# First feed-forward stage: output products that wait row by row, swapped output banks, and a low rank product one row later

### What does this kernel compute?

```python
def _L0_ffn_ref(x, fast_b, w_fc, w_proj, u, v, gate):   # x: layer norm of (8, 512, 512)
    h = _bitlinear(x, w_fc) + gate * (x @ v.T @ fast_b.T @ u.T)   # hidden 2048, rank 16
    r = jnp.maximum(h, 0.0)
    return _bitlinear(r * r, w_proj)
...
x = x + _L0_ffn_ref(_layernorm(x, axis=-1), L0_ffn_fast_b, ...)
```

### What was edited?

The first output tile waits for `sq_lo` of each inner row just ahead of that row's two products, instead of for all 16 rows. The output tiles go to banks 7, 6, 7, 6 instead of 6, 7, 6, 7, with the semaphores to match. The low rank product of inner row m is issued after the eight products of row m + 1, and that of the last row directly behind that of the row before it.

```diff
-            outs = [(f"out{t}", f"o{t % 2}") for t in range(NT)]
+            outs = [(f"out{t}", f"o{1 - t % 2}") for t in range(NT)]
             z = [("z", "o1")]
...
+                def low_rank(part, b, m):
+                    if m == 0:
+                        plan.wait_evacuated(pe, part, b, "z")
+                    pe.matmul(psum[:, 2 + m % 4, :], w["u"][:, m * P:(m + 1) * P], zs, start=False, stop=True)\
+                        .then_inc(plan.computed[f"f{m % 4}"], 1)
...
                         for n in range(2 * KC):
                             pe.matmul(bank, w["fcT"][:, n % KC, m * P:(m + 1) * P], xT[:, n // KC, n % KC, :],
                                       start=(n == 0), stop=False)
-                        if m == 0:
-                            plan.wait_evacuated(pe, part, b, "z")
-                        pe.matmul(bank, w["u"][:, m * P:(m + 1) * P], zs, start=False, stop=True)\
-                            .then_inc(plan.computed[f"f{m % 4}"], 1)
+                        if m >= 1:
+                            low_rank(part, b, m - 1)
+                    low_rank(part, b, MH - 1)
                     for t in range(NT):
                         if part == "body" and t < 2:
                             turn(part, b, b + 1, t)
                         plan.wait_free(pe, part, b, f"out{t}")
-                        if t == 0:
-                            pe.wait_ge(sq_lo, START + (b + 1) * MH)
                         for m in range(MH):
+                            if t == 0:
+                                pe.wait_ge(sq_lo, START + b * MH + m + 1)
                             for i in range(2):
-                                last = pe.matmul(psum[:, 6 + t % 2, :], h[:, i, m, t * P:(t + 1) * P],
+                                last = pe.matmul(psum[:, 7 - t % 2, :], h[:, i, m, t * P:(t + 1) * P],
                                                  w["projT"][:, m, :], start=(m == 0 and i == 0),
                                                  stop=(m == MH - 1 and i == 1))
-                        last.then_inc(plan.computed[f"o{t % 2}"], 1)
+                        last.then_inc(plan.computed[f"o{1 - t % 2}"], 1)
...
-                        dve.tensor_tensor(tmp[:, t, :], psum[:, 6 + t % 2, :], w["out_scale"], ALU.mult)\
-                            .then_inc(plan.evacuated[f"o{t % 2}"], 1)
+                        dve.tensor_tensor(tmp[:, t, :], psum[:, 7 - t % 2, :], w["out_scale"], ALU.mult)\
+                            .then_inc(plan.evacuated[f"o{1 - t % 2}"], 1)
```

### Where does the old version spend its time?

How to read it: one execution, slowest core, us unless ns; L and a number is a source line. 1 busy time by engine, 2 the same in 40 slices (tenths; PEclk the granted TensorE clock), 3 DMA queues, 4 the chain that set the end, 5 groups by cost and what they waited for, 6 DMA issues and landing times.

```text
span 2203.1 us, 34587 instructions
## 1 busy us (share of the span) xinstructions
PE 1940.0 (88%) x13758; PEld 1113.1 (51%) x13758; DVE 1589.2 (72%) x2493; ACT 1066.3 (48%) x1477; POOL 566.2 (26%) x532
## 2 busy tenths in 40 slices
PE   6799999999984799999999939999996278989897
PEld 4566666666653344444444416676664134444443
DVE  6777877777748644455443368889887589999997
ACT  3644444444325432234322235555554488778872
POOL 1522222222200011000110002222221016666665
PEclk9899999999985899999999969999998599999998
DMA  5210000000220100000000030000001000000011
GB/s 195 77 39 1 1 1 1 1 2 1 77 80 0 48 0 0 0 0 0 0 0 0 1 135 2 1 1 1 2 1 39 0 1 1 20 20 20 20 39 39
DMA packets 22679, 47.99 MB, mean 22 GB/s; under 512 B 4480, under 2 KB 4608, under 8 KB 21504
## 3 DMA queue, kind: packets, MB, share of 16 engines
q1 hardware_dynamic: 22544, 46.10, 5.8%
HBM read 37.71 MB, written 8.39 MB: 21 GB/s over the span
## 4 chain that ended last, share of the span: by engine, by line
PE 67%; DVE 23%; ACT 4%; issue 4%; POOL 1%; DMA 1%; POOLq 0%; ACTq 0%; SPq 0%; DVEq 0%
PE psum L887 11%; PE psum L1448 10%; PE psum L803 10%; PE psum L1434 10%; PE psum L855 4%; PE psum L844 4%; PE psum L868 3%; DVE work_mem L2010 3%; DVE w_mem L2018 3%; PE psum L826 2%; DVE work_mem L2001 2%; PE psum L1888 2%; PE psum L878 2%; PE psum L814 1%; PE psum L1876 1%
## 5 line engine op out<-in xcount | busy, mean ns | idle before, releaser
L1119 POOL TENSOR_TENSOR work_mem<-work_mem 128x616 f32<-128x616 f32 x128 | 155.6, 1215 | 569.7 <-DVE work_mem L1003 569.7
L1876 PE MATMUL psum<-w_mem 128*128 128x512 f16 x1024 | 248.1, 389 | 40.8 <-DVE work_mem L2010 39.2
L803 PE MATMUL psum<-work_mem,w_mem 128*128 128x512 f16 x1152 | 262.7, 381 | 3.7 <-DVE work_mem L1040 1.6
L887 PE MATMUL psum<-w_mem,work_mem 128*128 128x512 f16 x1152 | 261.7, 382 | 2.8 <-DVE work_mem L1058 2.8
L1448 PE MATMUL psum<-w_mem,work_mem 128*128 128x512 f16 x1024 | 231.9, 389 | 17.1 <-DVE work_mem L1509 17.1
L1434 PE MATMUL psum<-work_mem,w_mem 128*128 128x512 f16 x1024 | 241.9, 379 | 0.0
L955 ACT ACTIVATE work_mem<-psum 77x1024 f16<-77x1024 f32 x128 | 130.3, 1018 | 128.3 <-PE psum L855 127.8
L2125 POOL TENSOR_TENSOR work_mem<-work_mem,ctxT 128x512 f32<-128x512 f32 x120 | 182.3, 1549 | 27.9 <-DVE ctxT L2051 15.0
L1876 PEld LDWEIGHTS psum<-w_mem 128*128 128x128 f16 x1024 | 98.4, 99 | 169.9 <-DVE work_mem L2010 54.6
L887 PEld LDWEIGHTS psum<-w_mem,work_mem 128*128 128x128 f16 x1152 | 111.9, 98 | 127.9 <-DVE work_mem L1058 3.3
L803 PEld LDWEIGHTS psum<-work_mem,w_mem 128*128 128x128 f16 x1152 | 110.8, 98 | 126.1 <-issue 4.2
(11 more groups left out here) (285 smaller groups left out, 3551.5 us busy)
## 6 DMA issues: line engine op xcount, KB each, us to landing
x_sb<-in_x SPq DMA_DIRECT2D x8, 1024.0 KB, 7.7
out_x<-x_sb SPq DMA_DIRECT2D x8, 1024.0 KB, 4.3
w_mem<-in_w_fc SPq DMA_DIRECT2D x1, 4096.0 KB, 14.8
work_mem<-in_w_proj SPq DMA_DIRECT2D x1, 4096.0 KB, 13.9
work_mem<-in_w2T SPq DMA_DIRECT2D x4, 1024.0 KB, 10.5
x_sb<-in_L_wkv SPq DMA_DIRECT2D x2, 1536.0 KB, 14.1
w_mem<-in_w1T SPq DMA_DIRECT2D x3, 1024.0 KB, 7.1
x_sb<-in_L_wq SPq DMA_DIRECT2D x1, 2048.0 KB, 7.7
```

What stands on the lines that cost most here:

```text
L803: last = pe.matmul(psum[:, bank(p), :], wq[:, wi, k, j * P:(j + 1) * P], xT[:, xi, k, :], start=(n == 0), stop=(n == 3 * KC - 1))
L887: last = pe.matmul(psum[:, bank(p), :], oT[:, t % 2, oi, c, :], wo[:, wi, c, :], start=(n == 0), stop=(n == 3 * OC - 1))
L1119: pool.tensor_tensor(e[:, g0 % 2], e[:, g0 % 2], mx[:, g0 % 2].unsqueeze(2).to_broadcast([P, 8, NKEY]), ALU.subtract).then_inc(less, 1)
L1876: last = pe.matmul(psum[:, g % FB, :], w["w1"][:, n % KC, m * P:(m + 1) * P], xT[:, b % 2, n // KC, n % KC, :], start=(n == 0), stop=(n == ...
```

### What were the times without the change?

| | us |
|---|---|
| measured time, median of 3 (lowest to highest) | 2205.01 (2204.03 to 2206.09) |
| the profiled execution: time / span in the trace | 2204.9 / 2203.1 |
| TensorE products busy | 1940.0 (88% of the span) |
| VectorE / ScalarE / GpSimd busy | 1589.2 / 1066.3 / 566.2 |
| mean granted TensorE clock | 0.945 of full speed |

### Faster or slower?

Faster: a run takes 1.5% less time than it did.

The kernel takes 2172.71 us (2171.73 to 2174.51) after the change, against 2205.55 us (2204.03 to 2207.24) before, four runs each. The ratio is 0.9852, with a 95% interval of 0.9835 to 0.9869: 32.8 us less, a gain of 1.5% that is clear of the noise. In the two profiled executions the span falls from 2203.1 to 2169.9 us, and the mean granted TensorE clock rises from 0.945 to 0.951.

What follows compares the result with a forecast made beforehand. TensorE was taken to bound the first feed-forward stage. Removed waits of 22.7 us, some 2 us of pipeline drain and 8.5 us from the slower clock sum to about 33 us, giving 2172 us, range 2166 to 2181.

Steps and rivals of the forecast that it cites:

- First step: Start of each sequence's output products: the wait for the last hidden row's subtraction goes, 17.1 us over eight waits.
- Second step: Start of the next sequence's z: the wait for the fourth output tile's scaling in the same bank goes, 5.6 us.
- Third step: At both removed TensorE gaps: some 2 us more saved, because a gap also drains the pipeline.
- Fourth step: The 32 products after the output gap: slower clock after idle goes, 1.69 us in five of eight sequences, 8.5 us.
- Fifth step: Low rank products one row later: may delay the last subtraction 1 to 1.5 us, still some 3 us before needed.
- The way to come out slower: First output tile: row waits make bursts, products at half pace, costing 57 us against 33 saved, 2229 us; slower 0.02.

### Why was the prediction right?

The forecast of 2172 us, with the time at 2172.71, held in its sum, and in the trace its terms held too. That it came within 0.7 us is in part luck: the four runs alone spread over 2.8 us.

**The main cause.** TensorE bounds this stage, and the change removes its idle time at the start of the first output tile, and with it a lower clock behind that idle time. Before, the 32 products waited for all 16 inner rows; in sequence 1 the tile could have started at 831.7 us with 14 rows done, and VectorE's last two subtractions began only at 832.22. With the row by row wait alone, and nothing else changed, the kernel took 2178.78 us against 2204.99: 26.2 of the 32.8 us. The other 6 to 7 us come from the swapped output banks.

**First step: the wait ahead of the first output tile goes.** Right. It was 17.1 us by the waits. From the start of the two turned input tiles to the start of the output tile it was 3.06 us before and 0.87 after, so each of seven gaps gave back 2.19 us, and the one in the last sequence, which turns no tiles, 3.15. That is 18.5 us.

**Second step: the swapped banks end z's wait.** Right. The low rank input product z of the next sequence waited until the fourth output tile had left the same bank. These waits were 5.6 us; from start to start the term is 6.7. With this part added to the row by row wait, without the later low rank product, the kernel went from 2178.78 to 2171.05 us. In the traces the stage, from its first turned tiles to its last scaling of an output tile, got shorter by 6.8 us (475.93 to 469.13).

**Third step: the refill of the pipeline, put at some 2 us.** Right in size: starts moved by 0.17 us more than the idle time of each output gap (2.19 against 2.02) and 0.16 us more at z (0.95 against 0.79), 2.5 us in all.

**Fourth step: the slow products are due to the gap, 8.5 us.** Right as to the cause, and this was the step that was only read off a coincidence, with five slow sequences of eight put in where its rows showed three of the first five. In the trace before, four of the first seven sequences took 8.77 us for the tile instead of 7.08, and the last sequence lost 1.64 us in the same way: 4 x 1.69 + 1.64 = 8.4. In the slow tile of sequence 1 the granted clock was 0.51 for 3.2 us. Filling the gap of the kernel before with useless products, so that the tile began no sooner, brought the clock there to 1.00 and shortened the stage by 8.5 us in the trace; the kernel took 2199.14 us against 2204.99, 5.9 us less (3.5 to 7.5 by the interval). So the size of 8.5 us is shown for the traced executions; over all runs it was somewhat less. The three terms together make 18.5 + 6.7 + 8.4 = 33.6 us; the stage became shorter by 33.7 (502.83 to 469.12), and the kernel by 32.8.

**Fifth step: the later low rank product does no harm.** Right, but only beside the row by row wait. It pushes the last subtraction back by 1.2 us (it ends 4.18 us after the turned tiles begin instead of 3.01; 1 to 1.5 us were forecast), and the data are still there an estimated 3.2 us before they are needed. With the wait for all rows kept, that delay is paid in every sequence: the other two parts of the change took 2210.80 us, slower than the 2204.99 before, although z's wait was gone. As for a gain, putting the low rank product back gave 2171.05 us with the same ratio of 0.9852: none shows.

**The way to come out slower** was that the waits row by row would break the tile into bursts at half pace. It did not happen: the tile takes 7.07 us without an idle time inside, since the rows are ahead of it.

### What carries over to other kernels?

Where a product sums over rows that another engine makes one by one, and its engine bounds the stage, let it wait for each row as it comes to it; the price of waiting for all is the gap, and on top of it the lower clock that the gap may bring. Count a gap from start to start and look at the pace of the products behind it: here a wait listed as 17.1 us was worth 26.9 in the traced stage. A reordering that makes the last row later showed no cost here while the consumer started with the first row and came to the last one 3.2 us after it was made; it cost 1.2 us in each sequence as soon as the consumer waited for all.

### What did the runs show of the hardware that had not been expected?

The lower clock does not come with every gap of the same length: 2.02 us of idle time, always behind the same work, was followed by slow products in four of seven sequences of the kernel before; the eighth sequence had 2.98 us of idle time and slow products too. 3.20 us of idle time, in the change without its row by row wait, still left the first sequence at 7.08 us, while the other seven were slow. Nor does the clock fall at one moment: over the first 1.56 us of the tile it averaged 0.91 in sequence 1 of the kernel before and 0.60 in sequence 3. The 0.79 to 0.88 us of idle time ahead of z was followed by full pace in all seven cases, and so was a remaining gap of 0.96 us in the last sequence of the run with the filled gap (27.80 us for its 128 products, where 29.43 were taken before).

The Trainium skill ("TensorE: Matmul & The Clock Gate", Part 1: The HAM clock gate) says that the moment at which the clock changes varies, because the activity monitor runs freely and does not start anew with the kernel. That would fit the mixed picture; no run here shows the monitor itself.
